# Second norm and residual of a state-space block made chunk by chunk inside its last group, with the residual loaded there and the base weights' low half made earlier

## The chip, the cores and the metric

One NeuronCore of a Trainium2 chip runs the whole program. The metric is the time of one execution on the device in microseconds, as the median of several runs. A profile of one execution gives the engines' timelines: TensorE (PE), VectorE (DVE), ScalarE (ACT), GpSimd (POOL) and the queue that issues the loads and stores (SP).

## The reference, cut to what matters

The input is 2 sequences of 512 tokens with 512 channels, in f32.

```python
x = x + layernorm(attn(layernorm(x)))     # attn: a state-space block with 128 heads in 8 groups
x = x + layernorm(ffn(layernorm(x)))      # ffn: base linear + low-rank experts, top 2 of 28
```

`attn` projects the normed input to a gate, x, B, C and dt; convolves and silus x, B, C; runs the state-space recurrence in chunks; multiplies by the silu of the gate; norms each of the 8 groups of 1024 channels by its root mean square; and projects back with `out_proj_w`. `ffn` adds to `xf @ base_W.T` the contributions of two experts of rank 8, chosen by `xf @ gate_W.T`.

What the change touches is the seam between the two lines: `r = layernorm(attn output)`, `x = x + r`, `layernorm(x)`, and the transposed high and low parts of the latter, which the ffn multiplies.

## The kernel before, in words

Matrix products in f32 are made of three products: high part by high part, high by low, low by high. ScalarE copies the high part of an operand, GpSimd or VectorE subtracts it for the low part.

A sequence (loop over `b`, two of them) has a prologue (norm of the input, dt, first tiles), eight groups and an end. A group has 8 steps (`s`, 0 to 7): two halves of its heads (`h`), each with 4 chunks of 128 tokens (`c`). The first seven groups are a loop on the device; the last is written out apart (`last`), so code under `if last` exists once per sequence. In each step TensorE makes the state product (L700) and the diagonal product (L709), transposes the next chunk of x, multiplies the gate for the next step, transposes y and multiplies it with the output weights (`out_product`, lines 531 to 533 of a common helper). VectorE, in program order, makes `make_mix` (L1363), the low part of y (`yt_lo`, L1440), the sum of the previous chunk into `acc` (`sum_out`, L1265), `lo_mix` (L1369), `var` (L1455), `y_off` (L1462), then `open_step` of the next step (`y_sum`, L1409), `take_out` (`out_tmp`, L1259), and `xs` and the seed for the step after that. GpSimd multiplies y with the gate as soon as `y_sum` stands (L1125), makes low parts and the power that turns a variance into a reciprocal root. Each engine runs its own list in order, and semaphores tie them together; there is no planner.

`acc` holds the output of four chunks. The contribution of the last group to chunk `c` is added behind the step that follows it: chunk 0 in step 5, chunk 1 in step 6, chunk 2 in step 7, chunk 3 behind the last product. In the last group VectorE also takes the statistics (L1449) of a chunk right behind its sum.

Behind the groups VectorE waits for all of `acc`, takes the last chunk's statistics (L1196), aggregates all four (L1198), adds epsilon (L1199), and GpSimd takes the power of the four columns at once (L1037), behind the low half of the base weights (`lo_load`, L1048). Then for each chunk VectorE norms `acc` (L1205), adds it to the residual in `x_cm` (L1485), takes statistics (L1486, L1487) and epsilon (L1488); GpSimd's power for this chunk follows (L1169); `normed_again` (L1210) writes the second norm. TensorE transposes it (L612), ScalarE makes its high part (L853), VectorE its low part (`lo_turned`, L1215). TensorE multiplies each chunk with the router and the experts' first factors (`route`), then all chunks with the base weights (into `ring` and `ps_s`), while VectorE picks the experts.

The residual is loaded into `x_cm[:, 0]` when y of the last step has been transposed (L512); this tile holds half of the group's x until its transposes in step 3. The next sequence's input is loaded when `acc` is complete (L517).

```python
layer_norm(lambda c: acc[:, c, :], chunks=range(CHUNKS - 1, CHUNKS))
dve.wait_ge(res_in, 16 * (b + 1))
for c in range(CHUNKS):
    link(normed(acc[:, c, :], acc[:, c, :], c))
```

`link` makes VectorE wait for its own instruction, so that the next one sees its result.

Of the kernel before, what the change touches and what calls it, by code (L numbers as in the profile page):

```python
# [90 lines left out]
def layer_kernel(nc, x_in, w_xbc, w_dt, w_gate, w_out, w_base, w_routed, w_lora_b, params,  # L91
# [3 lines left out]
    with ExitStack() as ctx:  # L95
# [129 lines left out]
        ln2_var, ln2_pow = sem("ln2_var"), sem("ln2_pow")  # L225
        turned, turned_hi, turned_lo = sem("turned"), sem("turned_hi"), sem("turned_lo")
# [144 lines left out]
        def _(sp):  # L371
# [89 lines left out]
            for b in range(BATCH):  # L461
# [21 lines left out]
                def body(g, last):  # L483
                    for s in range(STEPS):
# [9 lines left out]
                        if s == 1:  # L494
                            load_gate(pick_half(w_gate, g, 1), gate_no(b, g, 0))
                            if not last:
# [3 lines left out]
                                             ).then_inc(par_in, 16)  # L500
                        if s == 4:
# [8 lines left out]

                sp.wait_ge(y_turned, done(b, GROUPS - 1, STEPS - 1))
                sp.dma_start(x_cm[:, 0, :, :], x_in[b].rearrange("(c p) n -> p c n", p=P)).then_inc(res_in, 16)  # L512
# [517 lines left out]
        def _(pool):  # L1030
# [8 lines left out]

            def lo_tile(n, slot):  # L1040
# [43 lines left out]
            for b in range(BATCH):  # L1084
# [29 lines left out]
                def body(g, last):  # L1114
                    steps = LAST_TILE_STEPS if last else TILE_STEPS
                    for s in range(STEPS):
# [46 lines left out]

                run_groups(pool, body)
                lo_load(wg_lo, wg_hi, gate_no(b, GROUPS, 0))
                power()
                for c in range(CHUNKS):
                    pool.wait_ge(ln2_var, b * CHUNKS + c + 1)
                    nc.gpsimd.tensor_tensor(ln2_rstd[:, c:c + 1], veps[:, c:c + 1], minus_half[:, :],  # L1169
                                            ALU.pow).then_inc(ln2_pow, 1)  # L1170
# [6 lines left out]
        def _(dve):  # L1177
# [11 lines left out]
            def layer_norm(src, ready=None, chunks=range(CHUNKS)):  # L1189
# [3 lines left out]
                for c in chunks:  # L1193
# [99 lines left out]
            for b in range(BATCH):  # L1293
# [184 lines left out]
                dve.wait_ge(acc_done, (b + 1) * GROUPS * CHUNKS)  # L1478
# [4 lines left out]
                for c in range(CHUNKS):  # L1483
# [5 lines left out]
                    if c > 0:  # L1489
                        normed_again(c - 1)  # L1490
# [133 lines left out]
```

## Time and profile before

| | |
|---|---|
| median of 3 runs | 1816.24 us (1814.25 to 1818.52) |
| the profiled execution | 1815.0 us |
| its span | 1812.9 us |
| TensorE busy | 1691.0 us (93%) |
| VectorE busy | 1446.9 us (80%) |
| ScalarE busy | 1359.0 us (75%) |
| GpSimd busy | 1102.8 us (61%) |

The span runs from the first to the last instruction; the execution's own time holds a little more around it. Shares are averages over the whole span. The end of the first sequence lies at about 860 to 905 us, that of the second at about 1750 to 1813 us. In timelines a matmul's end is modelled, and an instruction can start before the recorded end of the one ahead of it on its engine.

### The profile page before, as it was taken

What the parts mean: (1) busy time and instruction counts of PE and PEld (TensorE: products, weight loads), DVE (VectorE), ACT (ScalarE), POOL (GpSimd) and SP (SyncE); (2) the same over time, 40 slices, a digit from 0 to 9 for tenths busy, and PEclk for the clock granted to TensorE, in tenths of its full rate; (3) what the DMA queues carried; (4) which work ended last, traced back from release to release, by engine and by line L of the source; (5) the groups of instructions that cost most, each with busy time, mean ns of one, the idle gap of its engine ahead of it and who ended that gap; (6) DMA issues with size and microseconds to landing.
All of it is one profiled execution on the core that took longest, in us unless ns stands there. A gap on an engine that the chain in (4) does not pass through costs nothing.

```text
span 1812.9 us, 31946 instructions
## 1 busy us (share of the span) xinstructions
PE 1691.0 (93%) x10152; PEld 1309.8 (72%) x10280; DVE 1446.9 (80%) x2075; ACT 1359.0 (75%) x2014; POOL 1102.8 (61%) x930
## 2 busy tenths in 40 slices
PE   4799999999999999998677999999999999999966
PEld 3577777777777777776555777777777777777644
DVE  5678888887978888887776787888888888878775
ACT  3688888788788888887147878888888888887741
POOL 3366666676667666664335666776666666667640
PEclk9899999999999999999889999999999999999998
DMA  6121222222212112211222131122121221211110
GB/s 147 56 68 67 71 76 71 76 71 63 85 53 69 62 69 67 81 54 36 82 82 87 48 102 53 49 76 71 71 82 66 82 71 47 100 53 47 70 38 24
DMA packets 49114, 124.20 MB, mean 69 GB/s; under 512 B 15296, under 2 KB 15936, under 8 KB 40624
## 3 DMA queue, kind: packets, MB, share of 16 engines
q1 hardware_dynamic: 49072, 123.66, 20.6%
q8 instruction: 23, 0.38, 0.1%
q14 instruction: 19, 0.16, 0.0%
HBM read 120.46 MB, written 2.88 MB: 68 GB/s over the span
## 4 chain that ended last, share of the span: by engine, by line
PE 85%; DVE 7%; issue 3%; ACT 3%; POOL 1%; DMA 1%; SPq 0%; POOLq 0%; DVEq 0%; ACTq 0%
PE ring L531 21%; PE ring L533 20%; PE ring L532 20%; PE ps_y L709 5%; PE ps_s L700 4%; PE ps_s L676 4%; PE ps_x L740 3%; PE ps_x L669 3%; PE ps_diff L662 2%; DVE conv L1226 1%; PE ring L594 1%; DMA tile_raw<-w_xbc 1%; ACT L843 1%; POOL out_raw L1055 0%; ACT yt_hi L982 0%
## 5 line engine op out<-in xcount | busy, mean ns | idle before, releaser
L1226 DVE SCALAR_TENSOR_TENSOR conv<-ring,par,conv 128x511 f32<-128x511 f32 (+2 forms) x480 | 357.6, 747 | 64.1 <-ACT conv L833 51.4
L531 PE MATMUL ring<-xn_hi,tile_hi 128*128 128x512 f32 x648 | 296.3, 457 | 8.8 <-DVE conv L1226 5.1
L1125 POOL TENSOR_TENSOR y<-y_sum,gate 128x512 f32<-128x512 f32 x96 | 124.2, 1294 | 256.1 <-DVE y_sum L1409 256.1
L1042 POOL TENSOR_TENSOR tile_lo<-tile_raw,tile_hi 128x512 fp32r<-128x512 f32 x162 | 208.1, 1292 | 80.8 <-ACT tile_hi L808 80.8
L532 PE MATMUL ring<-xn_lo,tile_hi 128*128 128x512 f32 x648 | 256.6, 396 | 0.0
L533 PE MATMUL ring<-xn_hi,tile_lo 128*128 128x512 f32 x648 | 256.3, 396 | 0.0
L531 PE MATMUL ring<-wg_hi,xn_hi 128*128 128x512 f32 x536 | 220.3, 411 | 2.7 <-POOL wg_lo L1048 2.1
L531 PE MATMUL ring<-wo_hi,yt_hi 128*128 128x512 f32 x512 | 206.3, 403 | 13.4 <-DVE yt_lo L1440 13.0
L1048 POOL TENSOR_TENSOR wg_lo<-load_raw,wg_hi 128x512 fp32r<-128x512 f32 x136 | 175.7, 1315 | 65.1 <-ACT wg_hi L814 65.1
L533 PE MATMUL ring<-wg_hi,xn_lo 128*128 128x512 f32 x536 | 210.1, 392 | 0.0
L532 PE MATMUL ring<-wg_lo,xn_hi 128*128 128x512 f32 x536 | 209.1, 390 | 0.0
L532 PE MATMUL ring<-wo_lo,yt_hi 128*128 128x512 f32 x512 | 203.8, 398 | 0.0
L533 PE MATMUL ring<-wo_hi,yt_lo 128*128 128x512 f32 x512 | 203.5, 397 | 0.0
L1440 DVE TENSOR_TENSOR yt_lo<-ps_x,yt_hi 128x512 fp32r<-128x512 f32 x128 | 88.4, 691 | 135.7 <-ACT yt_hi L982 135.7
L833 ACT ACTIVATE conv<-ring,par 128x512 f32<-128x512 f32 x160 | 124.9, 781 | 92.0 <-PE ring L533 92.0
L839 ACT ACTIVATE x_cm<-conv 128x512 f32<-128x512 f32 x128 | 80.5, 629 | 146.2 <-DVE conv L1226 146.1
L1369 DVE TENSOR_TENSOR mix_lo<-ps_diff,mix_hi 128x1024 bf16<-128x1024 f32 x128 | 156.2, 1221 | 30.1 <-ACT mix_hi L950 30.0
L1103 POOL TENSOR_TENSOR xs_lo<-xs,xs_hi 128x512 bf16<-128x512 f32 x128 | 171.8, 1343 | 2.3 <-ACT xs_hi L946 2.3
L1363 DVE SCALAR_TENSOR_TENSOR ps_diff<-ps_diff,gram 128x1024 f32<-128x1024 f32 x128 | 157.0, 1226 | 17.9 <-ACT ps_diff L940 17.3
L1097 POOL TENSOR_TENSOR xd<-xs,end_dec 128x512 f32<-128x512 f32 x96 | 114.0, 1187 | 85.4 <-DVE xs L1346 85.4
L940 ACT ACT_TABLE_LOAD x128 | 164.2, 1283 | 2.2
L531 PEld LDWEIGHTS ring<-xn_hi,tile_hi 128*128 128x128 f32 x648 | 124.3, 192 | 54.7 <-issue 27.7
(178 smaller groups left out, 4447.9 us busy)
## 6 DMA issues: line engine op xcount, KB each, us to landing
tile_raw<-w_xbc SPq DMA_DIRECT2D x160, 256.0 KB, 2.7
load_raw<-w_gate SPq DMA_DIRECT2D x32, 1024.0 KB, 6.4
out_raw<-w_out SPq DMA_DIRECT2D x32, 1024.0 KB, 4.9
part<-x_in SPq DMA_DIRECT2D x2, 1024.0 KB, 7.3
rows_rhs<-cum_rows SPq DMA_DIRECT2D x128, 6.0 KB
rows_lhs<-cum_rows SPq DMA_DIRECT2D x128, 6.0 KB
load_raw<-w_base SPq DMA_DIRECT2D x2, 1024.0 KB, 8.1
x_cm<-x_in SPq DMA_DIRECT2D x2, 1024.0 KB, 5.3
```

Of the source, the lines that this page charges most:

```text
L531: nc.tensor.matmul(dst, lh, rh, start=(k == 0), stop=False)
L532: nc.tensor.matmul(dst, lh, rl, start=False, stop=False)
L533: last = nc.tensor.matmul(dst, ll, rh, start=False, stop=(k == n - 1 and not group))
L833: nc.scalar.activation(conv[:, buf, :], ring[:, bank, :], ACT.Identity, bias=par[:, o + 4:o + 5], scale=par[:, o + 3:o + 4]).then_inc(conv ...
L940: nc.scalar.activation(ps_diff[:, :, :], ps_diff[:, :, :], ACT.Exp).then_inc(decay_done, 1)
L1042: nc.gpsimd.tensor_tensor(tile_lo[:, slot, :], tile_raw[:, slot, :], f(tile_hi[:, slot, :]), ALU.subtract).then_inc(tile_lo_done, 1)
L1048: last = nc.gpsimd.tensor_tensor(dst[:, k, :], load_raw[:, k, :], f(hi[:, k, :]), ALU.subtract)
L1103: nc.gpsimd.tensor_tensor(xs_lo[:, :], xs[:, :], xs_hi[:, :], ALU.subtract).then_inc(xs_lo_done, 1)
L1125: nc.gpsimd.tensor_tensor(y[:, :], y_sum[:, :], gate[:, s % 2, :], ALU.mult).then_inc(y_done, 1)
L1226: ins = nc.vector.scalar_tensor_tensor(out=total[:, d:SEQ], in0=ring[:, bank, 0:SEQ - d], scalar=par[:, o + 3 - d:o + 4 - d], in1=total[:, ...
L1363: nc.vector.scalar_tensor_tensor(out=ps_diff[:, :, :], in0=ps_diff[:, :, :], scalar=1.0, in1=gram[:, c:c + 1, :].to_broadcast([P, HALF_HEA ...
L1369: nc.vector.tensor_tensor(mix_lo[:, :, :], ps_diff[:, :, :], mix_hi[:, :, :], ALU.subtract).then_inc(mix_lo_done, 1)
```

## The change

The loads: the sync queue loads the residual in step 4 of the last group, when the transposes of step 3 are done, ahead of the routed weights; the load behind the groups goes.

GpSimd: the low half of the base weights is made in step 7 of the last group, behind y and ahead of `rstd`. The joint power of the first norm becomes one power per chunk (`acc_power`); those of the second norm (`second_power`) stand between them, from the end of step 5 on.

VectorE: statistics, aggregate and epsilon of chunk `c` (`measure`) stand behind `var` in steps 5, 6, 7 and behind the last group. Norm, residual, statistics and epsilon of the sum (`add_residual`) of chunk 0 stand in step 6, of chunk 1 in step 7, both ahead of `y_off` of the step, of chunks 2 and 3 behind the group. `normed_again(0)` opens step 7.

```diff
 # sync queue, in the groups' body
+if s == 4 and last:
+    sp.wait_ge(x_turned, done(b, g, CHUNKS - 1))
+    sp.dma_start(x_cm[:, 0, :, :], x_in[b].rearrange("(c p) n -> p c n", p=P)).then_inc(res_in, 16)
 # sync queue, behind the groups
-sp.wait_ge(y_turned, done(b, GROUPS - 1, STEPS - 1))
-sp.dma_start(x_cm[:, 0, :, :], x_in[b].rearrange("(c p) n -> p c n", p=P)).then_inc(res_in, 16)
 # GpSimd, in the body: behind y of the step; and at the end of the step
+if is_last(last, s):
+    lo_load(wg_lo, wg_hi, gate_no(b, GROUPS, 0))
...
+if last and s == CHUNKS + 1:
+    acc_power(b, 0)
+if last and s == CHUNKS + 2:
+    acc_power(b, 1)
+    second_power(b, 0)
+if last and s == CHUNKS + 3:
+    second_power(b, 1)
+    acc_power(b, 2)
 # GpSimd, behind the groups
-lo_load(wg_lo, wg_hi, gate_no(b, GROUPS, 0))
-power()
-for c in range(CHUNKS):
-    pool.wait_ge(ln2_var, b * CHUNKS + c + 1)
-    nc.gpsimd.tensor_tensor(ln2_rstd[:, c:c + 1], ...).then_inc(ln2_pow, 1)
+acc_power(b, 3)
+second_power(b, 2)
+second_power(b, 3)
 # VectorE
+def measure(c):
+    dve.wait_ge(acc_done, bg_no(b, GROUPS - 1, c))
+    link(nc.vector.bn_stats(stats[:, c, :], acc[:, c, :]))
+    link(nc.vector.bn_aggr(mv[:, c, :], stats[:, c, :]))
+    nc.vector.tensor_scalar(veps[:, c:c + 1], mv[:, c, 1:2], EPS, None, ALU.add).then_inc(acc_var, 1)
+def add_residual(c):
+    dve.wait_ge(acc_pow, b * CHUNKS + c + 1)
+    dve.wait_ge(res_in, 16 * (b + 1))
+    link(normed(acc[:, c, :], acc[:, c, :], c))
+    link(nc.vector.tensor_tensor(x_cm[:, 0, c, :], x_cm[:, 0, c, :], acc[:, c, :], ALU.add))
+    link(nc.vector.bn_stats(stats[:, c, :], x_cm[:, 0, c, :]))
+    link(nc.vector.bn_aggr(mv2[:, c, :], stats[:, c, :]))
+    nc.vector.tensor_scalar(veps[:, c:c + 1], mv2[:, c, 1:2], EPS, None, ALU.add).then_inc(ln2_var, 1)
 # VectorE, in the body: in make_mix's place; behind sum_out; behind var
+else:
+    normed_again(0)
...
-if last:
-    dve.wait_ge(acc_done, bg_no(b, g, c - 1))
-    link(nc.vector.bn_stats(stats[:, c - 1, :], acc[:, c - 1, :]))
...
+if s > CHUNKS and last:
+    measure(c - 1)
+    if c > 1:
+        add_residual(c - 2)
 # VectorE, behind the groups, in place of the joint norm and its loop
+measure(3)
+add_residual(2)
+normed_again(1)
+lo_turned(2 * CHUNKS * b + CHUNKS, 0)
+add_residual(3)
+normed_again(2)
+lo_turned(2 * CHUNKS * b + CHUNKS + 1, 1)
+normed_again(3)
+lo_turned(2 * CHUNKS * b + CHUNKS + 2, 2)
+lo_turned(2 * CHUNKS * b + CHUNKS + 3, 3)
```

## Rows read from the trace of the kernel before

**Rows 1.** The page: span, and the chain that ended last, by engine.

```profile
span 1812.9 us, 31946 instructions
...
PE 85%; DVE 7%; issue 3%; ACT 3%; POOL 1%; DMA 1%; SPq 0%; POOLq 0%; DVEq 0%; ACTq 0%
```

**Rows 2.** Stretches: length, busy (count) of PE, PEld, DVE, ACT, POOL; clock; DMA share, GB/s.

```profile
864.60:869.30 4.70, 4.61 (x12) 3.20 (x12) 1.57 (x3) 0.00 (x0) 2.99 (x4) 0.64 0.61 217
869.30:879.80 10.50, 0.00 (x0) 0.00 (x0) 8.89 (x20) 0.00 (x0) 6.33 (x7) 0.65 0.72 253
879.80:891.80 12.00, 10.32 (x65) 9.64 (x66) 8.28 (x17) 3.67 (x5) 2.01 (x3) 0.74 0.01 2
891.80:902.70 10.90, 10.90 (x51) 8.95 (x50) 9.07 (x42) 0.20 (x1) 1.01 (x1) 1.00 0.00 0
```

**Rows 3.** Timeline of VectorE, steps 5 and 6: start us, length us, instruction, idle before.

```profile
848.35 0.68 DVE L1462 TENSOR_TENSOR y_off<-ps_s,cum_exp 128x512 f32<-128x512 f32 x1
...
857.32 0.69 DVE L1449 BATCH_NORM_STATS2 stats<-acc 128x6 f32<-128x512 f32 x1
...
859.19 0.20 DVE L1455 TENSOR_SCALAR var<-ssq 128x1 f32<-128x1 f32 x1
859.31 0.68 DVE L1462 TENSOR_TENSOR y_off<-ps_s,cum_exp 128x512 f32<-128x512 f32 x1
860.49 0.69 DVE L1409 TENSOR_TENSOR y_sum<-ps_y,y_off 128x512 f32<-128x512 f32 x1 [0.51 <-PE ps_y L709]
```

**Rows 4.** Timeline of VectorE, step 7 and behind it.

```profile
861.70 1.38 DVE L1381 TENSOR_TENSOR wo_lo<-out_raw,wo_hi 128x512 fp32r<-128x512 f32 x1
863.90 0.69 DVE L1440 TENSOR_TENSOR yt_lo<-ps_x,yt_hi 128x512 fp32r<-128x512 f32 x1 [0.83 <-ACT yt_hi L982]
...
869.30 0.69 DVE L1259 TENSOR_TENSOR out_tmp<-ring,part 128x512 f32<-128x512 f32 x1 [3.07 <-PE ring L533]
870.10 1.00 DVE L1265 SCALAR_TENSOR_TENSOR acc<-out_tmp,rstd,acc 128x512 f32<-128x512 f32 x1
...
872.28 1.19 DVE L1199 TENSOR_SCALAR veps<-mv 128x4 f32<-128x4 f32 x1
```

**Rows 5.** Timeline of VectorE, the norms behind the last group.

```profile
874.60 0.55 DVE L1205 TENSOR_SCALAR acc<-acc,mv,ln_rstd 128x512 f32<-128x512 f32 x1 [1.13 <-POOL ln_rstd L1037]
...
875.90 0.69 DVE L1486 BATCH_NORM_STATS2 stats<-x_cm 128x6 f32<-128x512 f32 x1
...
876.92 0.54 DVE L1205 TENSOR_SCALAR acc<-acc,mv,ln_rstd 128x512 f32<-128x512 f32 x1
...
879.23 0.54 DVE L1210 TENSOR_SCALAR x_cm<-x_cm,mv,ln_rstd 128x512 f32<-128x512 f32 x1
879.69 0.54 DVE L1205 TENSOR_SCALAR acc<-acc,mv,ln_rstd 128x512 f32<-128x512 f32 x1
...
882.46 0.68 DVE L1215 TENSOR_TENSOR xn_lo<-ps_x,xn_hi 128x512 fp32r<-128x512 f32 x1
...
886.43 0.54 DVE L1210 TENSOR_SCALAR x_cm<-x_cm,mv,ln_rstd 128x512 f32<-128x512 f32 x1
```

**Rows 6.** Timeline of TensorE: step 6 opening, and the first base product.

```profile
849.09 1.12 PE L700 MATMUL ps_s<-xd,bt 128*128 128x512 f32 x2 [0.30 <-DVE y_off L1462]
...
891.65 0.40 PE L531 MATMUL ring<-wg_hi,xn_hi 128*128 128x512 f32 x1
```

**Rows 7.** Timeline of GpSimd: the low half of the base weights.

```profile
868.05 5.39 POOL L1048 TENSOR_TENSOR wg_lo<-load_raw,wg_hi 128x512 fp32r<-128x512 f32 x4
```

**Rows 8.** Timeline of the sync queue, last group and behind it.

```profile
826.56 0.35 SPq L423 DMA_DIRECT2D out_raw<-w_routed  x1
...
871.13 0.40 SPq L517 DMA_DIRECT2D part<-x_in  x1
```

**Rows 9.** Lines 1265 and 1246: duration ns min/median/max, first and last start us.

```profile
L1265 DVE SCALAR_TENSOR_TENSOR acc<-out_tmp,rstd,acc x64: 741/1279/1806, 152.7 to 1761.2; 128x512 f32<-128x512 f32 x64
...
L1246 DVE TENSOR_SCALAR par<-par_next x18: 179/1139/1142, 18.8 to 1679.3; 128x50 f32<-128x50 f32 x18
```

More of the change, by code:

```diff
@@ L225, in layer_kernel @@
         ln2_var, ln2_pow = sem("ln2_var"), sem("ln2_pow")
+        acc_var, acc_pow = sem("acc_var"), sem("acc_pow")
         turned, turned_hi, turned_lo = sem("turned"), sem("turned_hi"), sem("turned_lo")
@@ L1038, in power, with acc_power, second_power @@
                                         ALU.pow).then_inc(ln_pow, 1)
+            def acc_power(b, c):
+                pool.wait_ge(acc_var, b * CHUNKS + c + 1)
+                nc.gpsimd.tensor_tensor(ln_rstd[:, c:c + 1], veps[:, c:c + 1], minus_half[:, :],
+                                        ALU.pow).then_inc(acc_pow, 1)
+            def second_power(b, c):
+                pool.wait_ge(ln2_var, b * CHUNKS + c + 1)
+                nc.gpsimd.tensor_tensor(ln2_rstd[:, c:c + 1], veps[:, c:c + 1], minus_half[:, :],
+                                        ALU.pow).then_inc(ln2_pow, 1)
             def lo_tile(n, slot):
@@ L1162, in body @@
                                        range(2 * c, 2 * c + 2))
-                run_groups(pool, body)
-                lo_load(wg_lo, wg_hi, gate_no(b, GROUPS, 0))
-                power()
-                for c in range(CHUNKS):
-                    pool.wait_ge(ln2_var, b * CHUNKS + c + 1)
-                    nc.gpsimd.tensor_tensor(ln2_rstd[:, c:c + 1], veps[:, c:c + 1], minus_half[:, :],
-                                            ALU.pow).then_inc(ln2_pow, 1)
+                        if last and s == CHUNKS + 1:
[6 more added lines that the diff above has]
+                            acc_power(b, 2)
+                run_groups(pool, body)
+                acc_power(b, 3)
+                second_power(b, 2)
+                second_power(b, 3)
                 if b < BATCH - 1:
@@ L1187, in _, with layer_norm @@
             norms = [0]
-            def layer_norm(src, ready=None, chunks=range(CHUNKS)):
+            def layer_norm(src, ready=None):
                 made = []
-                for c in chunks:
+                for c in range(CHUNKS):
                     if ready:
@@ L1477, in _ @@
                 run_groups(dve, body)
-                dve.wait_ge(acc_done, (b + 1) * GROUPS * CHUNKS)
-                layer_norm(lambda c: acc[:, c, :], chunks=range(CHUNKS - 1, CHUNKS))
-                dve.wait_ge(res_in, 16 * (b + 1))
-                for c in range(CHUNKS):
-                    link(normed(acc[:, c, :], acc[:, c, :], c))
-                    link(nc.vector.tensor_tensor(x_cm[:, 0, c, :], x_cm[:, 0, c, :], acc[:, c, :], ALU.add))
-                    link(nc.vector.bn_stats(stats[:, c, :], x_cm[:, 0, c, :]))
-                    link(nc.vector.bn_aggr(mv2[:, c, :], stats[:, c, :]))
-                    nc.vector.tensor_scalar(veps[:, c:c + 1], mv2[:, c, 1:2], EPS, None, ALU.add).then_inc(ln2_var, 1)
-                    if c > 0:
-                        normed_again(c - 1)
-                    if c > 1:
-                        lo_turned(2 * CHUNKS * b + CHUNKS + c - 2, c - 2)
-                normed_again(CHUNKS - 1)
-                for c in range(CHUNKS - 2, CHUNKS):
-                    lo_turned(2 * CHUNKS * b + CHUNKS + c, c)
+                measure(3)
[8 more added lines that the diff above has]
+                lo_turned(2 * CHUNKS * b + CHUNKS + 3, 3)
                 dve.wait_ge(routed_ready, (b + 1) * CHUNKS)
```

## The prediction

> **What bounds the kernel now.** I read the page first (span, shares, the chain that ended last), then stretches around the end of a sequence, then the timelines of the engines there, at the end of the first sequence. The page gives TensorE 85% of the chain [rows 1]: the long middle of the kernel is bound by matmuls, and the change doesn't touch it. The change touches what happens once in each sequence, where the last group ends and the second norm begins. There the bound is another: between the last output product (it ends at 869.30, where VectorE's out_tmp takes it [rows 4]) and 879.80 TensorE did nothing at all while VectorE was busy 8.89 of 10.50 us, and TensorE's granted clock lay between its two levels (0.65, then 0.74 while it multiplied again [rows 2]). Base products start at 891.65 [rows 6], 22.35 us behind the out_tmp. So this tail is a chain on VectorE, and both sequences have one. Everything behind it (base product, routing, last norm, next sequence) hangs on its end, so it moves with it.
>
> All terms are made at the first sequence and doubled. The second differs in a few hundredths and has no sequence behind it.
>
> **The tail, what leaves it.** Today from out_tmp at 869.30 to the fourth normed_again at 886.43 [rows 4, 5]: 17.13 us. It holds one joint norm of all chunks (stats, four aggregates, a veps of 1.19 us, 1.13 us of waiting for GpSimd's power, [rows 4, 5]), then four rounds of norm, residual, stats.
>
> Two units are read from the start-to-start distances. One residual round, from the norm of one chunk to the next instruction behind its veps: 876.92 to 879.23, 2.31 us. One measure (stats, aggregate, veps) is the last part of such a round: 875.90 to 876.92, 1.02 us [rows 5]. One normed_again costs 0.46 (879.23 to 879.69), one lo_turned at most 0.68 [rows 5].
>
> After the change the tail on VectorE is out_tmp 0.80 (869.30 to 870.10 [rows 4]), acc 0.78 (its shortest is 0.741 [rows 9], plus 0.04 of a semaphore), measure 1.02, round of chunk 2 2.31, normed_again 0.46, lo_turned 0.68, round of chunk 3 2.31, normed_again 0.46, lo_turned 0.68: 9.50 us to the fourth normed_again. GpSimd's one-column powers lie beside other rounds here: each has a round or a measure's length before its reader, and the joint power's wait, 1.13 us [rows 5], is the bound for one. From the fourth normed_again to the base product I keep today's 5.22 us (886.43 to 891.65): turning, high part, low part, product of the last chunk are the same work in the same order. The first two turns come earlier and run in the gap that was idle. Gain of the tail: 17.13 - 9.50 = 7.6 us per sequence.
>
> **What the last group pays.** VectorE's new work sits in steps 5 to 7, and it isn't free there.
> - Step 5: measure(0) instead of the stats alone, and behind lo_mix, ahead of y_off. That adds about 0.29 (1.02 less the stats' step of 0.73). TensorE already waited 0.30 for y_off there [rows 6], so this goes on the path; since lo_mix comes earlier by the stats, part of it may come back: 0.2 us.
> - Step 6: measure(1) and the round of chunk 0 ahead of y_off: 0.29 + 2.31 = 2.6. Its reader, y_sum of step 7, waited 0.51 for TensorE today [rows 3], so 2.1 is left. With step 5: y_sum and all of step 7 later by 2.3, bounds 2.1 to 2.4.
> - Step 7, ahead of yt_lo: today lo_routed starts 1.21 behind y_sum's start and yt_lo at 3.41, of which 0.83 is waiting for ScalarE [rows 3, 4]. Now normed_again(0) stands between (0.46). Without any blocking lo_routed would end about 0.8 later than it starts, well before yt_lo's turn.
> - Step 7, behind yt_lo: today 5.40 us from yt_lo to out_tmp (863.90 to 869.30), set by TensorE's product. VectorE's own work there becomes yt_lo 0.6, acc 0.78, var 0.12 (859.19 to 859.31), measure 1.02, round of chunk 1 2.31: 4.83. That fits under 5.40, but only without waits.
>
> **The base weights' low half** (four instructions of GpSimd, 5.39 us [rows 7]) moves from behind the group to just behind the last y. Today it lies beside the tail, and the veps there took 1.19 and acc 1.00 [rows 4]. Line 1265 (two SBUF inputs) takes 741 to 1806 ns, line 1246 (a scalar operation from SBUF to SBUF) 179 to 1142 [rows 9]: both are long where a GpSimd instruction was under way at their start, so such an operation can lose 0 to 1.07 us. New beside these four: normed_again(0), lo_routed, acc(2), the norm and the sum of round 1; and acc(3) beside GpSimd's lo_routed. Six at 0 to 1.07 each. VectorE meets an instruction of 1.3 us at a random point, so I take 0.6 each. Ahead of yt_lo two of them use up the slack: 1.21 + 0.46 + 0.6 + 0.74 + 0.6 = 3.6 against 3.41, and up to 0.9 more if both wait fully; I take 0.5 (0 to 1.1). Behind yt_lo three: 4.83 + 1.8 = 6.6 against 5.40, so out_tmp is late by another 1.2 (0 to 2.6). acc(3): 0 (0 to 1.07), since rstd is done long before out_tmp when the latter is late.
>
> The trace agrees with the Trainium skill here ("SBUF — State Buffer", "Who interferes with whom"): a VectorE instruction with two SBUF inputs, or in a mode of two ports, and a GpSimd instruction that reads SBUF exclude each other for a whole instruction, the first to start wins. That rule speaks against this move: it puts 5.39 us of GpSimd beside the very step that VectorE now fills. With every one of the six meeting a whole instruction, the sum by the rule is that of the rival of full blocking below; by the shortest and median of line 1265 it is the forecast's.
>
> TensorE's clock: it idles some 2 us longer in step 7, and its last product already ran at 0.64 [rows 2]. At the lower level throughout (0.5), 4.61 us would be 5.9 (estimate, 4.61 x 0.64 / 0.5). That is +0 to 1.3, beside VectorE's 6.6, so it adds nothing in the forecast.
>
> **Moved at no cost.** The residual load leaves the end for step 4, where its wait is for transposes long done; the next entry of its queue, the routed weights, went out at 826.56 [rows 8], waiting for GpSimd. It goes out earlier, delays only by its own issue of some 0.4 us, and its data is read some 40 us later. With that cover gone its price would be a few us once per sequence. The next sequence's input load goes out with the last acc (871.13, [rows 8]); it is read only behind the routing, after 891.65: 4 us later hurts nothing. GpSimd's powers in steps 5 to 7 stand ahead of its next y, which waits for y_sum anyway.
>
> **Sum.** Last group 2.3 + 0.5 + 1.2 = 4.0; tail -7.6; net -3.6 per sequence, -7.2 for two. The profiled execution took 1815.0 (span 1812.9 and 2.1 around it): 1807.8. The median shown is 1.2 above that execution, so 1809.0. Bounds: nothing blocked, -7.6 + 2.1 = -5.5 each, 1805.2; all blocked, 2.4 + 1.1 + 2.6 + 1.07 = 7.2, -0.4 each, 1815.4.
>
> **Rivals.**
> - No blocking: the low half meets only operations that don't care. For it: stats and aggregates keep their 0.69 beside it in the tail. Against: rows 9. 2.3 per sequence instead of 4.0: 1805.6.
> - Full blocking, the port takes the wait's place: each of the six waits for a whole GpSimd instruction: 1815.4, no change. By the rule of the Trainium skill named above this is the most that can happen. Against: line 1265 has its median at 1279, half of the price.
> - Only one tail pays: at the first sequence something of the next one's opening (input load, x tiles, first weights) sets the end of the gap. For it: its loads are issued there. Against: 20 us between 871.13 and 891.65. One sequence's 3.6: 1812.6.
> - Slower: TensorE's clock. With its idle time cut into pieces it might not return to the upper level before the base product. That product's stretch was 10.90 us at 1.00 [rows 2]; at the lower level it would take 10.9 more per sequence: 2 x (10.9 - 3.6) = +14.6, 1831. It decides from a third of that product at the lower level. For it: 0.65 and 0.74 in the tail. Against: today's gap is longer and unbroken, and the clock is back at 1.00 by 891.80.
>
> **How the numbers follow.** About 0.2% (3.6 us) is what a measurement can tell from no change: faster means below 1812.6. Forecast 0.52, its own range 1806.5 to 1812.5; no blocking 0.19; full blocking 0.13; one tail 0.10; clock 0.06. Faster: 0.52 x 0.95 + 0.19 + 0.10 x 0.5 = 0.73; slower 0.07 (the clock, and a little of full blocking); same 0.20. Range: the two bounds, 1805 to 1815.5, which leave out the clock and some of the edges of the others.
>
> **What would show it.** Right: y_sum of the last step some 2.3 us later behind yt_lo of step 6; the norm or the sum of round 1, or acc, longer than 0.54, 0.69, 0.74 beside the low half; out_tmp to fourth normed_again 9.5 instead of 17.1; TensorE's gap behind the last product broken by a first turn at once. Wrong: fewer than 2 us net per sequence, TensorE's waits for y_off spread into steps 5 and 6, a base product below clock 1.00, or VectorE waiting for the residual or for a power.

## The result and the profile after

The changed kernel takes 1806.01 us (median of 6 runs, 1803.64 to 1811.48), the kernel before 1815.35 (6 runs, 1813.54 to 1818.52). The ratio is 0.9943, 95% interval 0.9929 to 0.9958: 7.6 to 12.9 us less. The forecast was 1809.0 with a range of 1805.0 to 1815.5. By the time alone the rival of no blocking, 1805.6, lies nearer to the result than the forecast does, and the forecast's own range (1806.5 to 1812.5) just misses it; what the timelines say decides between the two.

From here on the stretch from the yt_lo of step 5 of the last group to the copy of the router's logits is called the seam. It holds all that the change touches. From the page after, span and chain:

```profile
span 1809.6 us, 31958 instructions
...
PE 84%; DVE 7%; issue 3%; ACT 3%; POOL 1%; DMA 1%; POOLq 0%; DVEq 0%; ACTq 0%
```

Beside [rows 1] this shows next to nothing: the two seams are 86 of 1810 us. The timeline of VectorE after, first seam, with the idle time before an instruction and its releaser in brackets (the top row is from the program's opening):

```profile
13.70 2.47 DVE L1218 BATCH_NORM_STATS2 stats<-part 128x6 f32<-128x512 f32 x4 [13.70 <-DMA part<-x_in]
...
857.40 0.69 DVE L1481 TENSOR_TENSOR yt_lo<-ps_x,yt_hi 128x512 fp32r<-128x512 f32 x1 [1.36 <-ACT yt_hi L984]
...
861.11 0.55 DVE L1227 TENSOR_SCALAR acc<-acc,mv,ln_rstd 128x512 f32<-128x512 f32 x1
861.69 0.69 DVE L1458 TENSOR_TENSOR x_cm<-x_cm,acc 128x512 f32<-128x512 f32 x1
...
863.43 0.68 DVE L1503 TENSOR_TENSOR y_off<-ps_s,cum_exp 128x512 f32<-128x512 f32 x1
864.22 0.69 DVE L1431 TENSOR_TENSOR y_sum<-ps_y,y_off 128x512 f32<-128x512 f32 x1
...
865.42 1.11 DVE L1232 TENSOR_SCALAR x_cm<-x_cm,mv,ln_rstd 128x512 f32<-128x512 f32 x1
866.45 1.75 DVE L1403 TENSOR_TENSOR wo_lo<-out_raw,wo_hi 128x512 fp32r<-128x512 f32 x1
868.13 0.68 DVE L1481 TENSOR_TENSOR yt_lo<-ps_x,yt_hi 128x512 fp32r<-128x512 f32 x1
868.73 1.15 DVE L1287 SCALAR_TENSOR_TENSOR acc<-out_tmp,rstd,acc 128x512 f32<-128x512 f32 x1
...
870.94 1.60 DVE L1227 TENSOR_SCALAR acc<-acc,mv,ln_rstd 128x512 f32<-128x512 f32 x1
872.58 0.69 DVE L1458 TENSOR_TENSOR x_cm<-x_cm,acc 128x512 f32<-128x512 f32 x1
...
874.33 0.69 DVE L1281 TENSOR_TENSOR out_tmp<-ring,part 128x512 f32<-128x512 f32 x1
875.12 0.75 DVE L1287 SCALAR_TENSOR_TENSOR acc<-out_tmp,rstd,acc 128x512 f32<-128x512 f32 x1
...
876.93 0.55 DVE L1227 TENSOR_SCALAR acc<-acc,mv,ln_rstd 128x512 f32<-128x512 f32 x1
...
883.68 0.54 DVE L1232 TENSOR_SCALAR x_cm<-x_cm,mv,ln_rstd 128x512 f32<-128x512 f32 x1
...
889.18 0.28 DVE L1532 COPY logits<-ps_diff 128x112 f32<-128x112 f32 x1 [1.78 <-PE ps_diff L535]
```

Read it by distances and set them beside [rows 4, 5]. From out_tmp (874.33) to the fourth normed_again (883.68) there are 9.35 us, which were 17.13. In exchange y_sum of the last step stands 6.82 behind the yt_lo before it (it was 4.56), yt_lo 3.91 behind y_sum (3.41), out_tmp 6.20 behind yt_lo (5.40). No bracket stands on yt_lo or out_tmp any more: in this sequence VectorE has become the engine that sets step 7. What made it so long is on GpSimd, in the same stretch:

```profile
861.26 0.79 POOL L1045 TENSOR_TENSOR ln_rstd<-veps,minus_half 128x1 f32<-128x1 f32 x1 [0.46 <-DVE veps L1451]
...
866.21 6.05 POOL L1062 TENSOR_TENSOR wg_lo<-load_raw,wg_hi 128x512 fp32r<-128x512 f32 x4
...
872.90 1.50 POOL L1081 TENSOR_TENSOR wo_lo<-out_raw,wo_hi 128x512 fp32r<-128x512 f32 x1
874.48 0.54 POOL L1051 TENSOR_TENSOR ln_rstd<-veps,minus_half 128x1 f32<-128x1 f32 x1
874.99 0.54 POOL L1045 TENSOR_TENSOR ln_rstd<-veps,minus_half 128x1 f32<-128x1 f32 x1
```

The low half lies from 866.21 to 872.26. The norm that takes 0.55 at 861.11 and at 876.93 takes 1.60 at 870.94, in its midst. Around it y took 1.26 (864.99 to 866.25). So the normed_again at 865.42, beside y, took 1.11, and lo_routed 1.75.

Stretches after (length; busy time and count of PE, PEld, DVE, ACT, POOL; granted clock; DMA share; GB/s): step 7 from y_sum on, the last output product, the tail, turns and router, the first 10.90 us of the base product, and a piece of the second sequence's prologue:

```profile
864.85:868.86 4.01, 0.73 (x4) 0.42 (x5) 4.01 (x6) 1.21 (x3) 3.87 (x3) 0.74 0.00 0
868.86:874.06 5.20, 5.20 (x14) 4.11 (x15) 5.03 (x9) 0.00 (x0) 5.20 (x5) 0.55 0.00 0
874.33:883.68 9.35, 4.00 (x20) 3.83 (x19) 8.87 (x21) 1.19 (x2) 3.47 (x6) 0.64 0.67 247
883.68:889.18 5.50, 5.50 (x45) 5.31 (x44) 1.93 (x5) 2.48 (x3) 0.00 (x0) 0.99 0.17 69
889.00:899.90 10.90, 10.90 (x51) 8.95 (x50) 8.94 (x42) 0.20 (x1) 1.01 (x1) 1.00 0.00 0
950.00:955.00 5.00, 4.17 (x12) 3.21 (x13) 2.94 (x4) 2.47 (x5) 1.29 (x1) 0.71 0.49 140
```

Second row: the last product took 5.20 us, at a clock of 0.55 of full speed, near the lower of its two levels; before it took 4.61 at 0.64 [rows 2]. It ends at 874.06, only 0.27 us ahead of VectorE's out_tmp. In the second sequence it took 5.49 and ended 0.04 us ahead, and out_tmp came 6.26 behind yt_lo. So two chains are level there. Fifth row: the base product needs its 10.90 us at 1.00, exactly as in [rows 2].

The seam by its marks, in us (first sequence / second where they differ):

| stretch | before | after |
|---|---|---|
| yt_lo of step 5 to yt_lo of step 6 | 10.96 | 11.11 |
| to y_sum of step 7 | 4.56 | 6.82 |
| to yt_lo of step 7 | 3.41 | 3.91 |
| to the last out_tmp | 5.40 | 6.20 / 6.26 |
| to the fourth normed_again | 17.13 | 9.35 / 9.36 |
| to the logits | 5.42 | 5.50 / 5.85 |
| seam | 46.88 | 42.89 / 43.31 |

The two seams gave 7.6 us. Yet this profiled execution, 1811.48, is the longest of its six runs and only 3.5 shorter than that of before (1815.0). Where the other 4 went shows in stretches that the change doesn't touch. VectorE's first statistics on its timeline of before, released by the opening load:

```profile
9.93 2.47 DVE L1196 BATCH_NORM_STATS2 stats<-part 128x6 f32<-128x512 f32 x4 [9.93 <-DMA part<-x_in]
```

After has this row at 13.70 (top row of its VectorE above). The input came 3.8 us later, and the first yt_lo of group 0 stood at 93.18 instead of 91.84: 1.3 us lost. And from the logits of the first sequence to the first yt_lo of the second it took 93.97 instead of 91.12: 2.9 us more. The last row of stretches above is in it; the same five microseconds of before:

```profile
950.00:955.00 5.00, 2.44 (x12) 1.83 (x11) 3.74 (x5) 4.42 (x7) 2.29 (x2) 1.00 0.46 131
```

Twelve matmuls in both, 4.17 us at a clock of 0.71 and 2.44 at 1.00. Whether these two losses belong to the change was the first thing to test.

### The profile page after: what moved, and what is told of

It is laid out like the page before. It is cut to its first block, busy times and chain, and to the rows that moved or that the text cites. A ratio compares the mean times of both kernels' runs of the same rounds, so it can differ in the third digit from the quotient of the medians.

```text
span 1809.6 us, 31958 instructions
## 1 busy us (share of the span) xinstructions
PE 1694.9 (94%) x10152; PEld 1314.5 (73%) x10280; DVE 1453.3 (80%) x2081; ACT 1358.2 (75%) x2014; POOL 1106.2 (61%) x936
## 4 chain that ended last, share of the span: by engine, by line
PE 84%; DVE 7%; issue 3%; ACT 3%; POOL 1%; DMA 1%; POOLq 0%; DVEq 0%; ACTq 0%
PE ring L533 20%; PE ring L535 20%; PE ring L534 20%; PE ps_y L711 5%; PE ps_s L702 4%; PE ps_s L678 4%; PE ps_x L671 3%; PE ps_x L742 3%; PE ps_diff L664 2%; DVE conv L1248 1%; PE ring L596 1%; DMA part<-x_in 1%; ACT L845 1%; POOL out_raw L1069 0%; POOL wg_lo L1062 0%
```

## The experiments

**The changed kernel and the kernel before once more.** No edit. Two theories: the seams are shorter and the rest is scatter (A), or the change costs something in the next prologue (B).

> The changed kernel once more, timed and profiled. The seam is the stretch from yt_lo of step 5 of the last group to the copy of the router's logits: before 46.88 and 46.88 us in the two sequences, after 42.90 and 43.31. Theory A (the seams carry the whole effect, 4.0 + 3.6 = 7.6 us, and the rest of the difference between executions is the opening load and TensorE's clock in the second prologue): the seams come out again within 0.3 us, the time is 6.5 to 10 us below the kernel before, and the stretch from the logits of sequence 1 to yt_lo of the first group of sequence 2 (91.1 before, 94.0 in the first profile of after) falls anywhere between 90 and 95, with a granted clock to match. Rival B (the change costs the second prologue 2.8 us, by its loads or by the clock left behind): that stretch is 94 again, and the time is 4 to 5 us below the kernel before.

1807.14 us (6 runs), ratio 0.9946, interval 0.9930 to 0.9963. Its profiled execution took 1804.09: seams 42.82 and 43.19, prologue 93.43, first statistics at 6.08. The prologue alone was no verdict, so before was profiled twice more:

> The kernel before, profiled once more. Theory A (opening load and TensorE's clock in the second prologue differ from execution to execution in either kernel): the seams are 46.88 again, but the first statistics (9.93 us in the first profile) and the stretch from the logits of sequence 1 to yt_lo of the first group of sequence 2 (91.12) come out otherwise, the latter up to 94. Rival B (the second prologue is longer only in kernels with the change): 91.1 again.

> The kernel before, profiled a third time. Theory A (its seam varies with TensorE's clock in step 7, 46.88 and 47.4 so far, and its second prologue, 91.1 and 93.4, likewise): seam between 46.8 and 47.6, prologue between 90.5 and 94.5, and where the stretch from yt_lo of step 7 to out_tmp is 5.7 or more, the granted clock of the last product is lower than where it is 5.4. Rival B (the two profiles differ for another reason): the longer seam with the same or a higher clock.

The kernel before: prologue 93.37 and 94.19, first statistics at 12.00 and 14.83, executions of 1817.21 and 1823.24. Its 91.12 had been a short one. Over all runs profiled here this stretch took 90.98 to 94.19 in kernels without the change's rounds and 90.99 to 94.84 in kernels with them, so the 2.9 us are not shown to be the change's. The mean is 1.1 us longer in the latter (eight executions against five), which this spread doesn't tell from none. Its seams were 47.41, 47.44, 47.49 and 46.85, where the first run had been expected to show 46.88 again. Where they are longer, the last product took 4.93 to 5.12 instead of 4.61. Over three profiles each, the seam of before is 47.16 on average; over two of after, 43.05. That is 4.1 less per sequence, 8.2 for two, and within the timed interval (7.6 to 12.9).

**The low half behind everything (of after).** Is its blocking what makes step 7 long?

```diff
-                        if is_last(last, s):
-                            lo_load(wg_lo, wg_hi, gate_no(b, GROUPS, 0))
...
                 second_power(b, 3)
+                pool.wait_ge(ln_out, 2 * CHUNKS * (b + 1))
+                lo_load(wg_lo, wg_hi, gate_no(b, GROUPS, 0))
```

> The changed kernel with the low half of the base weights made behind the fourth normed_again, where VectorE has nothing left that it could block. Theory A (VectorE is full in step 7 and each of its two-input operations waits for the GpSimd instruction under way): lo_routed 0.75 to 0.85 instead of 1.75, acc of chunk 2 0.74 instead of 1.15, the norm of chunk 1 0.55 instead of 1.60; out_tmp comes 0.9 to 1.5 us earlier in each sequence, then bound by TensorE's last product; the seam is 41.5 to 42.2 us; the time is 2 us (1 to 3) below after, unless the base product waits for the low half, up to 0.8 per sequence. Rival B (blocking is hidden behind TensorE's last product, which runs at the lower clock): out_tmp stays where it is, and the time is that of after or 1 us more.

1808.64 us, ratio 0.9952 (0.9934 to 0.9970). VectorE of this kernel, first sequence:

```profile
864.00 0.68 DVE L1403 TENSOR_TENSOR wo_lo<-out_raw,wo_hi 128x512 fp32r<-128x512 f32 x1
865.64 0.69 DVE L1481 TENSOR_TENSOR yt_lo<-ps_x,yt_hi 128x512 fp32r<-128x512 f32 x1 [0.96 <-ACT yt_hi L984]
...
868.05 1.21 DVE L1227 TENSOR_SCALAR acc<-acc,mv,ln_rstd 128x512 f32<-128x512 f32 x1
...
871.91 0.69 DVE L1281 TENSOR_TENSOR out_tmp<-ring,part 128x512 f32<-128x512 f32 x1 [0.79 <-PE ring L535]
```

lo_routed takes 0.68 (1.75 in after), acc(2) 0.74, and the norm waits only for GpSimd's lo_routed. VectorE has time to spare, and the two brackets say what is late next. Ahead of yt_lo it is ScalarE's high part: TensorE's transposes of y took 1.12 us at a clock of 0.50 here (0.73 in after, 0.66 in before), so yt_lo still came 3.88 behind y_sum, where after has 3.91. Ahead of out_tmp it is the last output product, which here took 5.49 us, so out_tmp came 6.27 behind yt_lo, as in after. In the second sequence the product took 4.77, and out_tmp came at 5.55. The seams, 43.23 and 42.13, miss the expected 41.5 to 42.2 in the first sequence, and the time shows no gain over after (0.9946 on the same chip). The blocking is real, but taking it away alone gives nothing where the clock is low.

**TensorE kept busy (of after).** The other chain alone: 14 matmuls into ps_diff, whose results nobody reads, ahead of y's transposes in step 7, and 6 ahead of the last output product. The output is unchanged.

```diff
+                        if is_last(last_group, s):
+                            for k in range(14):
+                                nc.tensor.matmul(ps_diff[:, 0:4, :].rearrange("p h i -> p (h i)"),
+                                                 xn_hi[:, k % KT, 0:P], xn_lo[:, k % KT, :],
+                                                 start=True, stop=True)
                         pe.wait_ge(y_done, done(b, g, s))
...
+                        if is_last(last_group, s):
+                            for k in range(6):
...
                         pe.wait_ge(yt_lo_done, done(b, g, s))
```

> The changed kernel with 20 more matmuls of TensorE in step 7 (14 ahead of the transposes of y, 6 ahead of the last product), whose results nobody reads, in time in which TensorE waited. Theory A (in after, VectorE and TensorE's last product end nearly together, VectorE last): the granted clock in the last product is 1.00 instead of about 0.6, its 12 matmuls take 3 us instead of 4.7 to 5.2; out_tmp comes only 0 to 0.3 us earlier in each sequence, and the seam is 42.5 to 43.3; the time within 1.5 us of after. Rival B (the lower clock of TensorE is what delays the last group): out_tmp 1 us or more earlier, the time 2 us or more below after. Rival C (the added matmuls delay the transposes of y): slower.

1808.51 us (4 runs), ratio 0.9951 (0.9936 to 0.9965). The last product's stretch here:

```profile
869.37:872.43 3.06, 3.06 (x14) 2.46 (x15) 2.99 (x6) 0.00 (x0) 3.06 (x3) 1.00 0.03 5
```

At a clock of 1.00 the twelve matmuls take 3.06 us instead of 5.20, and out_tmp still comes 6.21 and 6.23 behind yt_lo, with no bracket on it:

```profile
871.45 1.61 DVE L1237 TENSOR_SCALAR acc<-acc,mv,ln_rstd 128x512 f32<-128x512 f32 x1
...
874.85 0.69 DVE L1291 TENSOR_TENSOR out_tmp<-ring,part 128x512 f32<-128x512 f32 x1
```

The seams, 42.92 and 43.12, are those of after. With the first sequence of the run above this shows the tie: either chain alone holds out_tmp at about 6.2.

**The low half alone (of before).** Of the gain, how much is merely the low half leaving the tail?

```diff
+                        if is_last(last, s):
+                            lo_load(wg_lo, wg_hi, gate_no(b, GROUPS, 0))
...
                 run_groups(pool, body)
-                lo_load(wg_lo, wg_hi, gate_no(b, GROUPS, 0))
```

> The kernel before with one part of the change alone: the low half of the base weights in step 7, behind y. Theory A (in the tail it blocks acc and the joint veps, in step 7 it meets only lo_routed and acc of chunk 2, which TensorE's last product hides): out_tmp within 0.4 us of before, acc 0.75 to 1.0, veps 0.17 instead of 1.19; the seam 45.5 to 46.0 instead of 46.88, the time 1.5 to 3 us below before. Rival B (the blocking moves with it onto the path to the last product): out_tmp 0.7 to 1.5 us later, the time that of before.

1815.26 us (12 runs), ratio 0.9990 (0.9978 to 1.0003). Its VectorE:

```profile
865.40 1.48 DVE L1266 SCALAR_TENSOR_TENSOR acc<-out_tmp,rstd,acc 128x512 f32<-128x512 f32 x1
...
870.98 0.75 DVE L1266 SCALAR_TENSOR_TENSOR acc<-out_tmp,rstd,acc 128x512 f32<-128x512 f32 x1
...
872.90 0.17 DVE L1200 TENSOR_SCALAR veps<-mv 128x4 f32<-128x4 f32 x1
```

In the tail acc drops to 0.75 and veps to 0.17 (1.00 and 1.19 in [rows 4]), so the tail is 15.85 instead of 17.13. In step 7 acc is now blocked to 1.48, but there it costs nothing: out_tmp stays 5.39 behind yt_lo, waiting for TensorE. 0.4 to 0.5 us of the gain is lost again between the fourth normed_again and the logits (5.93 and 5.80 instead of 5.42). The seams are 46.10 and 45.96, 0.8 to 0.9 us below the first profile of before and 1.1 below its mean; the time can't be told from that of before. By difference some 3 of the change's 4 us belong to the rounds; no run moves them and leaves the low half in its old place.

**The rounds one step later (of after).** Chunk 0's round goes to step 7 and chunk 1's, with normed_again(0), to the tail.

```diff
-                        else:
-                            normed_again(0)
...
-                            if c > 1:
-                                add_residual(c - 2)
+                            if c > 2:
+                                add_residual(c - 3)
...
                 measure(3)
+                add_residual(1)
+                normed_again(0)
```

> The changed kernel with one round less inside the group: the round of chunk 0 stands in step 7 instead of step 6, that of chunk 1 behind the group, and normed_again(0) too. Theory A (from step 6 to the last norm VectorE has no idle time left worth the name, so a round costs 2.31 us wherever it stands): y_sum of step 7 2.3 us earlier against yt_lo of step 6, out_tmp some 2.7 earlier, the tail from out_tmp to the fourth normed_again 12.1 instead of 9.35; the seam 42.4 to 43.6 us and the time within 1.5 us of after. Rival B (the delay of y_sum is the true cost and most of the tail would be hidden behind TensorE's turns): 2 us or more per sequence faster than after. Rival C (inside the group a round is hidden, in the tail it is not): 2 us or more per sequence slower than after.

1809.02 us, ratio 0.9954 (0.9937 to 0.9971), against 0.9946 of after on the same chip; seams 43.35 and 43.13, as theory A expected. VectorE, the step 6 that is free again, and the tail's ends:

```profile
860.38 0.69 DVE L1431 TENSOR_TENSOR y_sum<-ps_y,y_off 128x512 f32<-128x512 f32 x1 [0.18 <-PE ps_y L711]
...
870.30 0.69 DVE L1281 TENSOR_TENSOR out_tmp<-ring,part 128x512 f32<-128x512 f32 x1
...
882.43 0.54 DVE L1232 TENSOR_SCALAR x_cm<-x_cm,mv,ln_rstd 128x512 f32<-128x512 f32 x1
```

y_sum is back at 4.56 behind yt_lo, waiting for TensorE; the tail is 12.13 instead of 9.35 (2.78: a round of 2.31 and a normed_again of 0.46). A round costs its length wherever VectorE sets the pace, and step 6 is such a place as much as the tail is.

**A shorter round (of after).** Norm and sum in one instruction, acc * rstd + x; the term mean * rstd is subtracted in the last sum of the kernel instead, which is the same sum in another order.

```diff
-                    link(normed(acc[:, c, :], acc[:, c, :], c))
-                    link(nc.vector.tensor_tensor(x_cm[:, 0, c, :], x_cm[:, 0, c, :], acc[:, c, :], ALU.add))
+                    link(nc.vector.scalar_tensor_tensor(out=x_cm[:, 0, c, :], in0=acc[:, c, :],
+                                                        scalar=ln_rstd[:, c:c + 1], in1=x_cm[:, 0, c, :],
+                                                        op0=ALU.mult, op1=ALU.add))
...
+                link(nc.vector.tensor_tensor(shift[:, :], mv[:, :, 0], ln_rstd[:, :], ALU.mult))
...
+                    nc.vector.scalar_tensor_tensor(out=x_cm[:, 0, c, :], in0=x_cm[:, 0, c, :],
+                                                   scalar=shift[:, c:c + 1], in1=fin[:, c % 2, :],
+                                                   op0=ALU.subtract, op1=ALU.add).then_inc(fin_done, 1)
```

> The changed kernel with a shorter round: residual and first norm in one VectorE instruction (acc times rstd plus x, in place of norm and sum); the first norm's mean times rstd, one number per token, which the second norm takes out again, is subtracted in the last sum of the kernel. Theory A (the seam is a chain on VectorE, so each instruction taken out of a round shows in full unless TensorE's last product takes over): a round 1.74 instead of 2.31; y_sum of step 7 0.57 earlier against yt_lo of step 6, from there to out_tmp 0.3 to 1.5 less, the tail 8.2 instead of 9.35; seam 40.3 to 41.3; the time 3 to 5.5 us below after. Rival B (the tail is bound by TensorE's turns and products, not by VectorE): the tail shrinks, but from the fourth normed_again to the logits grows by as much; the seam stays over 42.

1808.73 us, ratio 0.9950 (0.9936 to 0.9964). Step 6 gave 0.52 and the tail 1.05 as reckoned, but step 7 gave 0.39 and 0.00, and from the fourth normed_again to the logits it took 6.37 and 6.67 instead of 5.50 and 5.85. Seams: 41.81 and 42.57, which misses 40.3 to 41.3. The last product took 5.03 and 5.49 us here and ended with or after VectorE's work, so it capped step 7. In the tail it went as rival B said. Only the rounds up to the second normed_again lie on the path: from there to the logits it took 10.27 and 10.57 us (9.92 and 10.27 in after), although VectorE reached the fourth normed_again 0.52 sooner. That stretch is TensorE's turns and router, at a clock of 0.90 and 0.86 behind the fourth normed_again.

**All three together (of after).** Shorter round, low half behind, TensorE kept busy by the same unread matmuls.

> The shorter round, the added matmuls and the low half behind the fourth normed_again together. Theory A (two chains of nearly the same length; shorten both and out_tmp follows): yt_lo of step 7 to out_tmp 4.3 to 5.0 instead of 6.2, yt_lo of step 5 to out_tmp 25.3 to 26.2 instead of 28.05, the tail 8.2; from the fourth normed_again to the logits 5.0 to 5.5, and the base product perhaps up to 0.7 late for the low half; seam 39.0 to 40.0, the time 6 to 8 us below after, 16 to 18 below before. Rival B (something else, such as GpSimd's own list or ScalarE's high parts, is next at the same length): out_tmp less than 1 us earlier than with the shorter round alone.

1803.70 us (5 runs, 1800.93 to 1804.60), ratio 0.9920 (0.9907 to 0.9933). On the same chip, each of its five runs lies below all ten of the two kernels that make one of the edits only (1804.76 to 1811.66). After was not timed on that chip; its ratios on others were 0.9943 and 0.9946. Out_tmp comes 4.95 behind yt_lo (6.20) and yt_lo 3.42 behind y_sum (3.91); the seams are 40.23 and 40.28. From the fourth normed_again to the logits it takes 6.13 and 6.18, against an expected 5.0 to 5.5. So the seam missed its 39.0 to 40.0, and the median lies 13.7 us below that of before, where 16 to 18 was expected. Two halves of TensorE's turns and router:

```profile
875.45:879.57 4.12, 4.12 (x21) 4.12 (x21) 3.75 (x8) 0.60 (x1) 1.31 (x3) 0.51 0.69 254
879.57:884.62 5.05, 5.05 (x42) 4.86 (x41) 1.54 (x3) 2.48 (x3) 4.84 (x4) 1.00 0.00 0
```

Behind a wait of 5.71 us TensorE does its first 21 matmuls at 0.51, and the next 42 at 1.00 in little more time. The next edit fills that wait.

**The tail filled as well.** To the kernel of three edits, 18 more unread matmuls ahead of the second turn.

```diff
                 for c in range(CHUNKS):
+                    if c == 1:
+                        for k in range(18):
+                            nc.tensor.matmul(ps_diff[:, 0:4, :].rearrange("p h i -> p (h i)"),
+                                             wo_hi[:, 1, k % HT, 0:P], wo_lo[:, 1, k % HT, :],
+                                             start=True, stop=True)
                     turn_normed(2 * CHUNKS * b + CHUNKS + c, c)
```

> The shorter round, the low half behind the fourth normed_again and the matmuls of step 7, and 18 more unread matmuls between the first and the second turn of the tail, where TensorE waited 5.71 us. Theory A (with the shorter tail TensorE's first routing product at the lower level, 2.7 us, holds up the third turn): the granted clock is 1.00 from step 7 to the base product, that product takes 1.5 us, the stretch from the fourth normed_again to the logits is 4.9 to 5.5 instead of 6.15, the seam 39.0 to 39.7; the time 1 to 3 us below the version without them. Rival B (the base product then waits for the low half, or the turns for ScalarE): less than 0.4 us per sequence.

1802.86 us, ratio 0.9921 (0.9907 to 0.9935): no gain over 0.9920. The seams did shrink, to 39.60 in both sequences, with a clock of 1.00 throughout:

```profile
874.50:883.00 8.50, 7.55 (x57) 6.81 (x58) 6.30 (x12) 3.08 (x4) 5.69 (x6) 1.00 0.34 129
```

But from the logits to the first instruction of the last norm it took 26.18 instead of 25.60. TensorE's first matmul of the base product says why:

```profile
883.91 0.50 PE L534 MATMUL ring<-wg_hi,xn_hi 128*128 128x512 f32 x1 [0.32 <-POOL wg_lo L1078]
```

TensorE now waits for the low half, which had been put behind everything. The place that costs VectorE nothing has become too late.

**TensorE kept busy (of before).** Would the same trick have made the kernel before as fast as the change did? 8 and 5 unread matmuls at the two places shown above; the output is unchanged.

> The kernel before with 13 matmuls in step 7 whose results nobody reads (8 ahead of the transposes of y, 5 ahead of the last product), nothing else. Theory A (before, step 7 is bound by TensorE's last product at the lower clock; after, by VectorE, which is why the same matmuls gained nothing there): yt_lo of step 7 to out_tmp 3.5 to 4.2 us instead of 5.4 to 5.9, yt_lo of step 5 to out_tmp 22.3 to 23.2 instead of 24.3 to 25.2, the tail unchanged; seam 45.0 to 46.2; the time 2 to 5 us below before. Rival B (the clock's level in the last product costs nothing, VectorE or ScalarE is as late): seam 46.9 to 47.4, the time that of before.

1814.84 us (10 runs), ratio 0.9998 (0.9987 to 1.0009). Out_tmp came 3.85 behind yt_lo instead of 5.40, and the tail grew from 17.13 to 18.51. GpSimd and then VectorE of this kernel:

```profile
867.46 5.38 POOL L1058 TENSOR_TENSOR wg_lo<-load_raw,wg_hi 128x512 fp32r<-128x512 f32 x4
872.80 1.01 POOL L1047 TENSOR_TENSOR ln_rstd<-veps,minus_half 128x4 f32<-128x4 f32 x1
```

```profile
867.17 0.69 DVE L1269 TENSOR_TENSOR out_tmp<-ring,part 128x512 f32<-128x512 f32 x1 [1.52 <-PE ring L533]
...
870.45 1.19 DVE L1209 TENSOR_SCALAR veps<-mv 128x4 f32<-128x4 f32 x1
...
873.85 0.55 DVE L1215 TENSOR_SCALAR acc<-acc,mv,ln_rstd 128x512 f32<-128x512 f32 x1 [2.20 <-POOL ln_rstd L1047]
```

The joint power stands behind the low half in GpSimd's list and can't start before 872.80, however early VectorE is; the norm waits 2.20 for it, where it waited 1.13 [rows 5]. The seams are 46.79 and 46.76, where 45.0 to 46.2 was expected. So the tail of before had one more chain of nearly the same length, GpSimd's, which the prediction had seen only as a price on VectorE's instructions and as that wait of 1.13.

## Why the prediction held, and where its terms were off

- **What bounds the seam.** Held for the first part: a chain on VectorE set the tail as far as the second normed_again, and all behind it moved. The run with TensorE kept busy in before adds that GpSimd's list was late too: an edit to TensorE alone gained nothing there, and the change frees the tail of both others.
- **The path of the tail's end.** Here a step failed: the prediction followed VectorE to the fourth normed_again, but the path leaves it at the second, in both kernels. TensorE's second turn of before, then its second and its last turn of after:

```profile
882.60 1.12 PE L612 MATMUL ps_y<-ident,x_cm 128*128 128x128 f32 x4 [1.66 <-DVE x_cm L1210]
...
879.85 1.11 PE L614 MATMUL ps_y<-ident,x_cm 128*128 128x128 f32 x4 [5.35 <-DVE x_cm L1232]
...
885.44 0.60 PE L614 MATMUL ps_y<-ident,x_cm 128*128 128x128 f32 x4
```

  The second turn waits for VectorE's second normed_again (at 882.01 and 879.26). From there on TensorE does turns and router without a gap, and the last turn has no bracket: the fourth normed_again (883.68) is done before TensorE comes to it. From out_tmp to the second normed_again it took 12.71 us before and 4.93 after, and from there to the logits 9.84 before and 9.92 or 10.27 after. The forecast of the tail came out all the same, because VectorE's work between the second and the fourth normed_again is equally long in both (4.42). With the shorter round it was 3.90, and there this step misled: that part of the tail's 1.05 was no gain.
- **The tail.** Forecast -7.6, measured -7.78 (9.35 against a sum of 9.50). The powers found the cover that was claimed: no bracket names one in the tail.
- **Steps 5 and 6.** Forecast 0.2 and 2.1; measured 0.15 and 2.26. Together 2.41, at the upper bound of 2.4. The late-round run confirms the unit: 2.26 comes back when chunk 0's round leaves step 6.
- **The six waits.** Taken as 0.6 each in step 7, 3.0 for the five ahead of out_tmp. Measured against the unblocked durations: normed_again +0.57 (beside y, not the low half), lo_routed +1.07 (1.75 against 0.68 with the low half away), acc(2) +0.41, norm +1.06, sum 0. That is 3.1, and acc(3), taken as 0, was 0. The mean was right and the parts were not: two lost the whole 1.07 of the forecast's bound, two about half of it, two nothing. The Trainium skill ("SBUF — State Buffer", "Who interferes with whom") says that whichever of the two engines starts first holds the shared ports for its whole instruction; the traces agree for the operations of 512 columns (norm 1.60 beside the low half, 0.55 alone) and not for GpSimd's powers of one column (last section); the sum at 872.58 started ahead of GpSimd's instruction of 872.90 and didn't wait.
- **Ahead of yt_lo.** Forecast 0.5, measured 0.50, but this is in part luck. The forecast's own working gave 0.2 (3.6 against 3.41) before it was rounded up, and VectorE's blocked lo_routed isn't the only cause: with the low half away yt_lo still came at 3.88, for TensorE's transposes of y at the lower clock. In three of the six seams of before it stood at 3.76 to 3.87 already. Only with both cured, in the kernel of three edits, was it 3.42.
- **Behind yt_lo.** Forecast 1.2, measured 0.80 and 0.86. VectorE's 4.83 + 1.8 was 0.4 too high: its three waits came to 1.5 (0.41, 1.06 and 0).
- **TensorE's clock in the last product.** Here a step failed too. "+0 to 1.3, beside VectorE's 6.6, so it adds nothing" counted on 6.6, and 5.40 + 1.3 is 6.7, so the prediction's own numbers already allowed the tie. VectorE needed 6.2, the product 0.73 of lead, then 5.20 or 5.49 us: a tie, in which it added 0 and 0.06 us, and with the low half away (second experiment) this product set out_tmp.
- **The last 5.22.** Forecast unchanged from the fourth normed_again to the base product; to the logits, by the marks, it went from 5.42 to 5.50 and 5.85, and to 6.67 where VectorE was made faster. Turns and router started at the lower clock behind TensorE's gap in all kernels but the one with the tail filled, where they took 9.40 from the second normed_again instead of 9.83 to 10.57.
- **The base point.** Net -3.6 per sequence was forecast, -3.99 and -3.57 measured between the two profiles. But the profile of before held two of the three shortest of six seams of that kernel (46.88; the mean is 47.16), so the terms were all taken from a short last product of 4.61. Against the means the gain is 4.1 per sequence, and the terms ahead of and behind yt_lo are 0.3 and 0.6 instead of the forecast 0.5 and 1.2: these two were too high. The timed difference of 9.3 lies above the 7.2 forecast, which is just outside the interval of 7.6 to 12.9; 8.2 of it are seen in the seams, the remaining 1 is within the interval, and no run here assigns it.
- **Moved at no cost.** The sync queue of after:

```profile
810.84 0.41 SPq L505 DMA_DIRECT2D x_cm<-x_in  x1
...
827.88 0.35 SPq L424 DMA_DIRECT2D out_raw<-w_routed  x1
...
875.90 0.40 SPq L519 DMA_DIRECT2D part<-x_in  x1
```

The residual goes out at 810.84, 17 us ahead of the next entry, and is first read at 861.69, without a wait. The routed weights go out at 827.88, which is 826.56 [rows 8] plus the 1.3 us by which this execution opened later. The middle groups take 753.1 to 753.2 us in every kernel.

Of the rivals, no blocking falls by the norm's 1.60, and full blocking by the sum and acc(3). One tail only falls: both seams paid. It looked true of the first profile of after, whose prologue lost 2.9 us, until the kernel before showed the same prologue. The clock rival falls by the base product's 10.90 us at 1.00.

## What to carry to other kernels

Moving work from a serial tail into a step that looks idle gains the tail's length less what the step's engine has to queue; reckon that step as a full list on each engine, neighbours' ports included, for here two engines at a time were late within a microsecond of each other, and freeing a single one of them gave nothing that the timing could tell. Follow the path through a tail engine by engine: the last instruction of the busy engine need not lie on it. Take the difference of two kernels between marks around the change, in several profiles of both: one pair of whole executions here said 3.5 us where the timing said 9.3. Where TensorE waits in pieces, ask at which clock it resumes; work that nobody reads can hold it up, but pays only once the other chains are short.

## What the runs showed of the hardware

- GpSimd's powers of one column didn't block VectorE: the sum at 861.69 of after took its 0.69 with the power of 861.26 (0.79 long) under way, and acc at 875.12 took 0.75 beside the power of 874.99. Both read two operands from SBUF, and beside an instruction of 512 columns such operations lost up to 1.1 us. The powers paid instead: those of 861.26, 877.09, 879.42 and 882.79, each begun while a norm of VectorE was under way, took 0.77 to 0.80, the other four of this seam 0.54. GpSimd's spans are rough, and of the sums this rests on two pairs only.
- The same twelve matmuls of the last product took 3.06 us at a granted clock of 1.00 and 4.5 to 5.5 in the kernels that leave TensorE idle ahead of them. Unread matmuls in the gap held the clock at 1.00 in all four kernels that had them there.
- The second prologue, whose matmuls are the same in all these kernels, took from 90.98 to 94.84 us over the executions profiled here, and the opening load was first used between 6.08 and 14.83 us.
